# Order of the 32 x 32 contraction products over the strips of TensorE

### Which function is being tuned?

```python
def gather(yi, xi):
    valid = ((yi >= 0) & (yi < h_) & (xi >= 0) & (xi < w_)).astype(v.dtype)
    yc = jnp.clip(yi, 0, h_ - 1).astype(jnp.int32)
    xc = jnp.clip(xi, 0, w_ - 1).astype(jnp.int32)
    return v[bidx, yc, xc, gidx] * valid[..., None]
samp = (gather(y0, x0) * (wy0 * wx0)[..., None] + gather(y0, x0 + 1) * (wy0 * wx1)[..., None]
        + gather(y0 + 1, x0) * (wy1 * wx0)[..., None] + gather(y0 + 1, x0 + 1) * (wy1 * wx1)[..., None])
return jnp.einsum('bhwgkc,bhwgk->bhwgc', samp, weights)
...
x = x + _L0_conv_ref(_gn(x), ...)
```

### Which lines change?

The two inner loops of `contract` are reordered; every product, its operands and its place in PSUM stay the same. Before, j is the outer and jc the inner loop: four products in a row use one row strip (and one PSUM bank), each with another column strip. After, the inner loop runs over j with jc = (j + d) % 4, and d is the outer one: four products in a row use four row strips, four PSUM banks and four column strips. For each k the same 16 pairs are visited.

```diff
                 for k in range(xs):
-                    for j in range(4):
-                        rows = slice(32 * j, 32 * j + 32)
-                        for jc in range(4):
+                    for d in range(4):
+                        for j in range(4):
+                            rows, jc = slice(32 * j, 32 * j + 32), (j + d) % 4
                             x = jc * xs + k
                             last = pe.matmul(ps[32 * jc:32 * jc + 32, j, 0:256], vd[rows, ig % 2, x, :],
                                              asb[rows, x, :, :, :].rearrange("p i n m -> p (i n m)"),
```

### What does the profiler show before the change?

How to read it: one execution, slowest core, us unless ns; L and a number is a source line. 1 busy time by engine, 2 the same in 40 slices (tenths; PEclk the granted TensorE clock), 3 DMA queues, 4 the chain that set the end, 5 groups by cost and what they waited for, 6 DMA issues and landing times.

```text
span 1520.2 us, 63237 instructions
## 1 busy us (share of the span) xinstructions
PE 1208.4 (79%) x28236; PEld 937.6 (62%) x28236; DVE 903.6 (59%) x1619; ACT 732.1 (48%) x1403; POOL 697.1 (46%) x675
## 2 busy tenths in 40 slices
PE   3596877978997789998876899989878899865291
PEld 2365655656665568875565678865656688735291
DVE  7578674785767655446866464467776544464311
ACT  1454552545563446665633556664534466421060
POOL 6355453554433654438434744475337544420403
PEclk9577785786896669997987769998965899986596
DMA  6404122022000323542012305521103245200861
GB/s 147 134 24 114 42 44 94 26 53 94 26 26 11 104 69 90 160 128 54 25 39 79 85 26 161 167 70 35 39 11 104 69 120 172 69 16 0 247 181 53
DMA packets 166288, 121.96 MB, mean 80 GB/s; under 512 B 45641, under 2 KB 146050, under 8 KB 165506
## 3 DMA queue, kind: packets, MB, share of 16 engines
q1 hardware_dynamic: 161922, 109.53, 25.7%
q0 software_dynamic: 4096, 8.40, 1.9%
HBM read 89.38 MB, written 28.51 MB: 78 GB/s over the span
## 4 chain that ended last, share of the span: by engine, by line
PE 62%; DVE 21%; issue 8%; POOL 5%; ACT 2%; DMA 2%; DVEq 0%; SPq 0%; POOLq 0%; ACTq 0%
PE ps L758 16%; PE ps L773 14%; PE ps L746 7%; PE ps L933 5%; PE ps L946 5%; DVE asb L1364 4%; PE ps L781 3%; DVE yr L1354 2%; POOL ysb L670 2%; POOL picked L648 2%; PE ps L802 1%; DVE x_tok L1373 1%; PE ps L711 1%; PE ps L856 1%; PE ps L714 1%
## 5 line engine op out<-in xcount | busy, mean ns | idle before, releaser
L670 POOL TENSOR_TENSOR ysb<-yr,rw 128x512 f32<-128x512 f32 x512 | 548.8, 1095 | 603.7 <-DVE yr L1354 528.5
L758 PEld LDWEIGHTS ps<-xsb,ysb 36*64 36x64 f32 x16384 | 320.5, 158 | 143.0 <-issue 112.8
L758 PE MATMUL ps<-xsb,ysb 36*64 36x64 f32 x16384 | 359.2, 247 | 55.0 <-DVE x_tok L1373 24.1
L1364 DVE COPY asb<-ps 128x1024 f32<-128x1024 f32 x256 | 312.3, 1220 | 151.8 <-PE ps L758 150.4
L1056 ACT ACTIVATE xsb<-xr,pick 128x512 f32<-128x512 f32 x512 | 361.8, 764 | 4.4
L1354 DVE TENSOR_SCALAR yr<-ps 128x512 f32<-128x512 f32 x256 | 174.4, 681 | 226.5 <-PE ps L746 218.9
L773 PE MATMUL ps<-asb,vd 32*32 32x256 f32 x8192 | 215.6, 468 | 67.1 <-DVE asb L1364 52.6
L1046 ACT ACTIVATE xr<-ps 128x512 f32<-128x512 f32 x256 | 152.0, 594 | 168.3 <-PE ps L746 167.5
L746 PE MATMUL ps<-spread_b,lp 97*128 97x512 bf16 x512 | 187.8, 447 | 55.9 <-ACT xr L1046 23.0
L773 PEld LDWEIGHTS ps<-asb,vd 32*32 32x32 f32 x8192 | 154.2, 115 | 122.0 <-issue 94.6
L1063 ACT ACTIVATE osp<-ps 128x256 f32<-128x256 f32 x128 | 39.6, 401 | 280.0 <-PE ps L773 280.0
(11 more groups left out here) (235 smaller groups left out, 1098.1 us busy)
## 6 DMA issues: line engine op xcount, KB each, us to landing
ring<-in_L_ffn_W SPq DMA_DIRECT2D x154, 256.0 KB, 3.2
vd<-group_values SPq DMA_DIRECT2D x128, 128.0 KB, 2.8
asb<-in_L_ffn_W SPq DMA_DIRECT2D x30, 256.0 KB, 4.4
lp<-position_parts SPq DMA_DIRECT2D x96, 64.0 KB, 2.3
position_parts<-region SPq DMA_DIRECT2D x3, 1536.0 KB, 6.0
group_values<-region SPq DMA_DIRECT2D x32, 128.0 KB, 3.5
weight_rows<-region SPq DMA_DIRECT2D x4, 1024.0 KB, 5.9
rw<-weight_rows SPq DMA_DIRECT2D x32, 128.0 KB
```

The costliest lines, as they stand in the source:

```text
L670: pl.tensor_tensor(ysb[:, n % 2, pair * CHUNK:(pair + 1) * CHUNK, u, :], yr[:, k % 3, :, :], rw[:, ig % 2, u, first:first + CHUNK].rearran ...
L758: last = pe.matmul(o[:, :, NV * q:NV * q + NV], ysb[rows, n % 2, col, :, :].rearrange("p u y -> p (u y)"), xsb[rows, n % 2, col, :, :], st ...
L1364: dve.tensor_copy(asb[:, :, :, 2 * beta + pair, :].rearrange("p x i m -> p i x m"), ps[:, 2 * pair:2 * pair + 2, :].rearrange("p i (x m) - ...
```

### What were the times without the change?

| | before |
|---|---|
| median of 3 runs | 1516.63 us |
| profiled execution, its own time | 1522.03 us |
| its span | 1520.2 us |
| TensorE matmul busy | 1208.4 us, 79% |
| TensorE weight load busy | 937.6 us, 62% |
| VectorE busy | 903.6 us, 59% |
| ScalarE busy | 732.1 us, 48% |
| GpSimd busy | 697.1 us, 46% |
| mean granted TensorE clock | 0.806 |
| chain that ended last | TensorE 62%, of it L758 16%, L773 14%; VectorE 21%; issue 8% |

### What happened to the run time?

About level: a run takes 0.45% less time than it did.

| | before | after |
|---|---|---|
| median | 1520.59 us (20 runs) | 1514.44 us (20 runs) |
| ratio to before, 95% interval | | 0.9955 [0.9933, 0.9977] |
| span of the profiled execution | 1520.2 us | 1513.0 us |
| mean granted TensorE clock | 0.806 | 0.802 |

The kernel is faster by 0.45%, about 6 us: clear of the noise, but half of the 12 us that the prediction gave (and less than half of the way from 1520.59 us to 1505 us). The ratio is that of the fast runs; two slow ones of the kernel after count in its median alone, so the medians give 0.996. The page of the kernel after: the span, the shares by line of the chain that ended last, and the contraction's matmuls and weight loads among the costliest groups (columns as in the page before).

What follows compares the result with a forecast made beforehand. The contraction, 14% of the span on the path that sets the end, was taken as bounded by issue pace and streaming. At most 32 x 1.2 = 38 us could go; a third, 12 us, was expected: 1505 us, range 1472 to 1532.

Steps and rivals of the forecast that it cites:

- the 12 us that the prediction gave: Whole kernel: gain expected from the contraction at full clock, a third of 38 us, giving 1505 us; within 2%, chance 0.60.
- The contraction lies on the path that sets the end: Contraction, 7.12 us each, 32 times: next group's products wait behind it on TensorE, so nearly all, 14% of span, counts.
- what it gains the kernel gains: Contraction: any time saved there shortens the kernel by as much, since nearly all of it lies on the end-setting path.
- At half clock there is little to win: Contraction at 0.50 clock: instructions start every 29 ns, while streaming 512 cycles over 16 tiles already needs 27 ns.
- The estimate of two cycles a column: Contraction streaming: two cycles a column, estimated from 128-column instructions, so 512 cycles an instruction; 27 ns half, 13 ns full clock.
- At full clock at most a third can be won: Contraction at full clock: at most a third of some 3 us each, 32 x 1.2 = 38 us; a third of that expected.
- the prediction's own reading that the strip does not set the pace: Contraction and sampling step: similar pace at both clocks speaks for issue and loading setting it, whatever the row strip.
- The same pace in contraction and sampling products: Contraction 29 and 19 to 20 ns, sampling step 31 and 18 ns at half and full clock: speaks for issue pace.
- Slower way: Contraction: entering a row strip, four times as often, costs a fifth more, 45 us, 1562 us; over 2% slower, chance 0.13.
- Faster way: Contraction: weight loads of four strips overlap, half-clock stretch falls too, about 1470 us; over 2% faster, chance 0.27.

### Why the prediction had the place right and the gain wrong

**The main cause.** The kernel gained only 0.45% (0.2% when timed again, with an interval that holds 1) because the order of products on different tiles does not set the contraction's pace. A matmul starts every 26.0 ns at half clock before the change and every 25.9 ns after it; at full clock every 19.6 and 19.7 ns (distances over 200 ns left out). With these waits counted, 32 matmuls over all 16 tiles take 1057 ns before and 1058 ns after at half clock, 629 and 619 ns at full clock. Of eleven contractions that ran wholly at full clock in both traces, ten took the same time to 0.005 us once their pauses are taken off. With the column strip changing only with each fourth product the pace was again 25.9 and 19.6 ns. What matters is that neighbours lie on different tiles at all: with the eight products of one tile in a row a matmul waits out the stream before it (216 ns at full clock, 427 ns at half) and the kernel took 4011 us. What holds the contraction above its streams, at both clocks, is the number of instructions: the streams of 32 matmuls alone would need 853 and 427 ns, so each instruction costs 6 to 7 ns more, and with half the moving columns the same 6 to 7 ns were left (647 against 427 ns, 418 against 213 ns). Half as many matmuls with twice the columns, the same streaming, took 853 and 451 ns and brought the kernel to 1457.6 us, 57 us below the changed kernel's 1514.4 us.

**Point by point.**

- *The contraction lies on the path that sets the end, with 14% of the span.* Right: its share of the chain is 14% before and after, and with half the instructions 42 us less of the contraction (first start to last end, 219.8 to 177.5 us) came with 58 us less span, 1513.0 to 1455.2 us. That what it gains the kernel gains does not always hold: with half the moving columns it was 23 us shorter (196.9 us) and the span only 1.1 us.
- *At half clock there is little to win, since 16 tiles of 512 cycles give 27 ns.* Right for this change, too strong as said. The distance from the 17th to the 33rd start of a contraction is 427 ns, 512 cycles at 1.2 GHz, in either order; but in the rounds after it 16 matmuls take 529 ns, half of the 1057 ns above. A fifth could be won there, and with half the instructions it was. The estimate of two cycles a column is borne out by the run with one tile's products in a row, where starts are 216 and 427 ns apart.
- *At full clock at most a third can be won, and a third of that, 12 us, will be.* This is the step that failed. The room was there but the change took none of it: 19.6 ns before, 19.7 ns after. A third of the room was a guess between nothing and all, with no row behind it, and against the prediction's own reading that the strip does not set the pace. (Its sum is also off: a third of some 3 us is 1.0 us a contraction, 32 us in all and not 38.) The 6 us that were measured did not come from the pace. Part of them agrees with fewer matmuls in half-clock stretches: 2531, 2539 and 2688 with the row strip changing each time, 2917 and 3162 with it kept for four. With waits up to 380 ns counted a matmul takes 31 ns there and 20 ns at full clock, so 387 fewer are worth some 4 us; another 4 us of the trace are shorter pauses, which a second trace of the same kernel did not repeat. Whether the order has a hand in the clock was not tested, and where the 6 us come from stays open.
- *The same pace in contraction and sampling products, which have an eighth of the columns, speaks for a pace of issue.* Only half right. The sampling products have a quarter of the columns, 64 against 256. With half the columns the full-clock pace fell from 19.7 to 13.5 ns, so the columns count. 16 streams at once would allow 6.7 ns for 128 columns and 13.3 ns for 256 (512 cycles over 16 tiles, at 2.4 GHz, and half of that); the measured 13.5 and 19.7 ns lie 6 to 7 ns above in both. So the two kinds of instruction seem to run at one pace by coincidence; what sets the pace of the sampling products, whose weight loads have 64 columns in place of 32, was not tested.
- *Slower way: entering a row strip costs something.* Refuted: entering one four times as often left the pace as it was, and no time was lost.
- *Faster way: weight loads of one strip follow one another, those of four strips overlap.* Refuted for the same reason. The Trainium skill, "TensorE: Matmul & The Clock Gate", "The mechanism", says that a weight load overlaps with matmuls in flight only when the row group differs. By that rule the new order should have been clearly faster; the measurement decides, and before the change three of four products used the row strip of the product before them at no cost in pace. In both orders a matmul lasts 468 or 456 ns on average while one starts every 20 to 31 ns, so by the trace weights were loaded all the time while matmuls of the same row strip were in flight.

**Where more speed would have gone.** With half the columns the contraction's matmuls were busy for 54 us less, and the span fell by 1.1 us: idle time that issue ends rose from 10.3 to 41.3 us in the contraction and from 1.5 to 11.3 us in the products behind it, and the span at half clock from 599 to 646 us. Every pause over 380 ns stands at number 193 or 194 of a block of 256 in TensorE's list of instructions, the length of one packet of the instruction queue, and the pause ends 1.0 to 1.6 us after such a packet has landed. So TensorE there most likely waits for its instructions. The Trainium skill, "Runtime: NRT & Kernel Launch", "Instruction fetch mechanics", says that instructions come in blocks of 16 KiB, 256 instructions, and that their fetch is hidden behind the pace of issue. The blocks agree with the trace (222 packets of 3.64 MB in all); that the fetch is hidden does not, with 22 us of pauses in the contractions before the change.

### What carries over to other kernels?

When small products are spread over tiles of the array, see that neighbours lie on different tiles; which strips they share makes no difference worth counting (0.5% at most here, against a factor of eleven for one tile in a row). Count instructions before reordering them: a stream of short matmuls was held back by what each instruction costs and by pauses at the ends of instruction blocks, and wider moving operands in fewer instructions gave nine times what the order gave (57 us against 6 us). Before hoping for "part of the room", ask which row shows that the change can take any of it.

### What did the runs show of the hardware that was not expected?

- TensorE seems to run out of instructions at times. A contraction spends 512 of them, mostly in 5.6 to 8.8 us, and in the traces before and after the change it stood still for 0.4 to 3.6 us at number 193 or 194 of a block of 256; with shorter streams up to 4.9 us.
- Each instruction cost the contraction 6 to 7 ns on top of its streams at half clock as at full clock, with 128 and with 256 moving columns; with 512 columns it was 0 ns at half clock and 1.5 ns at full clock.
- The pauses of one and the same program varied by 5.6 us in sum between two executions (18.0 and 23.6 us in the contractions), about as much as the gain in question: one trace of each kernel would have named the wrong cause.
- The first 16 float32 matmuls of a contraction, with 256 columns each, start within 0.1 to 0.2 us of one another although they lie on eight tiles in pairs of two, and the 33rd starts 427 ns after the 17th at half clock; only the sequence of eight products on one tile brought the pace down to one stream at a time.
